# Expert weights split into high and low parts: the low part written over the raw weights, rings of six groups instead of four, splits up to four groups ahead

**Profiler page.** How to read it: one execution, slowest core, us unless ns; L and a number is a source line. 1 busy time by engine, 2 the same in 40 slices (tenths; PEclk the granted TensorE clock), 3 DMA queues, 4 the chain that set the end, 5 groups by cost and what they waited for, 6 DMA issues and landing times.

```text
span 123.6 us, 1923 instructions; the slowest of 8 cores (121.4 to 123.6 us)
## 1 busy us (share of the span) xinstructions
PE 113.3 (92%) x607; PEld 79.7 (64%) x612; DVE 76.4 (62%) x197; ACT 70.7 (57%) x127; POOL 28.9 (23%) x41
## 2 busy tenths in 40 slices
PE   6989999898999799999999999969983999999990
PEld 2534566354545478888888898425862787888880
DVE  0464678445997637965956865848589077953401
ACT  4059336384766099395585775787890197572210
POOL 8511903070443000040421412400013021421000
PEclk9999999999999999999999999999998699999999
DMA  3899939999529980005999999999800000000001
GB/s 107 156 302 314 326 107 287 343 345 355 192 36 318 219 278 8 0 0 178 277 268 293 306 294 313 325 316 362 296 11 0 0 0 0 5 5 0 0 0 42
DMA packets 6786, 21.58 MB, mean 175 GB/s; under 512 B 884, under 2 KB 1784, under 8 KB 6776
## 3 DMA queue, kind: packets, MB, share of 16 engines
q1 hardware_dynamic: 6632, 21.32, 55.9%
q10 hardware_dynamic: 144, 0.13, 0.3%
HBM read 21.32 MB, written 0.13 MB: 174 GB/s over the span
## 4 chain that ended last, share of the span: by engine, by line
PE 84%; DVE 5%; issue 4%; ACT 4%; ACTq 0%; DVEq 0%
PE ps L889 27%; PE ps L910 18%; PE ps L689 12%; PE ps L735 7%; PE ps L899 5%; PE ps L767 4%; PE ps L750 2%; PE ps L703 2%; DVE neg_max L524 1%; ACT L486 1%; ACT w_hi L364 1%; PE ps L780 1%; PE ps L856 1%; DVE x L641 1%; PE ps L793 1%
## 5 line engine op out<-in xcount | busy, mean ns | idle before, releaser
L290 POOL TENSOR_TENSOR w_lo<-raw,w_hi 128x512 fp32r<-128x512 f32 x19 | 24.4, 1288 | 80.7 <-ACT w_hi L364 66.7
L290 DVE TENSOR_TENSOR w_lo<-raw,w_hi 128x512 fp32r<-128x512 f32 x33 | 26.3, 834 | 6.9 <-ACT w_hi L364 6.8
L364 ACT ACTIVATE w_hi<-raw 128x512 fp32r<-128x512 f32 x48 | 27.8, 623 | 0.0
L910 PE MATMUL ps<-w_down,unitT 128*128 128x256 f32 (+1 forms) x104 | 24.5, 380 | 0.0
L689 PE MATMUL ps<-zeros 128*128 128x512 bf16 x66 | 21.2, 416 | 2.4 <-DVE zeros L538 1.2
L628 DVE SCALAR_TENSOR_TENSOR arena<-arena,rout,ps 128x96 f32<-128x96 f32 (+12 forms) x59 | 15.2, 325 | 11.4 <-ACT arena L445 9.5
L889 PE MATMUL ps<-w_hi,hT_hi 128*128 128x512 f32 (+1 forms) x52 | 18.6, 439 | 2.5 <-issue 2.4
L910 PEld LDWEIGHTS ps<-w_down,unitT 128*128 128x128 f32 (+1 forms) x104 | 18.8, 190 | 2.4 <-issue 0.3
L524 DVE TENSOR_REDUCE neg_max<-ps 128x2 f32<-128x512 f32 x16 | 11.1, 693 | 9.6 <-PE ps L735 9.6
L889 PE MATMUL ps<-w_lo,hT_hi 128*128 128x512 f32 (+1 forms) x52 | 16.5, 399 | 0.0
L889 PE MATMUL ps<-w_hi,hT_lo 128*128 128x512 f32 (+1 forms) x52 | 16.5, 399 | 0.0
(11 more groups left out here) (149 smaller groups left out, 107.7 us busy)
## 6 DMA issues: line engine op xcount, KB each, us to landing
raw<-in_weights SPq DMA_DIRECT2D x26, 512.0 KB, 8.3
w_down<-in_weights SPq DMA_DIRECT2D x13, 512.0 KB, 7.9
late<-in_late SPq DMA_DIRECT2D x1, 242.0 KB, 3.7
gather<-in_gather SPq DMA_DIRECT2D x1, 144.0 KB, 10.3
proj<-in_proj ACTq DMA_DIRECT2D x1, 131.0 KB, 2.8
x<-in_x SPq DMA_DIRECT2D x1, 128.0 KB, 2.6
mem<-in_mem SPq DMA_DIRECT2D x1, 128.0 KB, 2.7
out_x<-x SPq DMA_DIRECT2D x1, 128.0 KB, 1.9
```

The costliest lines, as they stand in the source:

```text
L290: eng.tensor_tensor(piece("lo", j, p), piece("raw", j, p), piece("hi", j, p).bitcast(F32), ALU.subtract).then_inc(lo_done[who], 1)
L364: high = Splitter(act, "A", lambda o, i: act.activation(o, i, ACT.Copy))
L910: m = pe.matmul(ps_acc, unitT[0:n, j % 2, u], w_down[0:n, j % DOWN_RING, w], start=(j == first and c == 0), stop=(j == last and c == chunk ...
```

**Starting point.**

| | before |
|---|---|
| time, median of 3 | 125.31 us (125.28 to 125.44) |
| the profiled execution's own time | 125.38 us |
| span of its slowest core (core 2) | 123.6 us |
| spans and clocks of the other cores | 121.4 us at a granted clock of 1.000 (core 5); 122.4 to 123.4 us at 0.985 or 0.986 (the rest) |
| busy on core 2 | PE 113.3 us, DVE 76.4, ACT 70.7, POOL 28.9 |
| 52 to 79 us (most of the first expert layer) | PE busy 27.00 of 27.00 us, ACT 19.05, DVE 18.85 |
| 94.70 to 98.01 us | PE busy 3.31 of 3.31 us, granted clock 0.51 |
| raw blocks of group 9 | issued on the DMA queue at 66.12 us |
| 98.01 to 121.30 us | PE busy 22.72 of 23.29 us, granted clock 1.00 |

**Reference program.**

```python
def reference(x, ctx, ...):                                  # x: 8 x 128 x 256
    x = x + xattn0(layernorm(x), ctx, ...)                   # 16 heads of 8
    x = x + ffn0(layernorm(x), ...)                          # 16 experts of 176 units, top 4, and a shared one of 704
    x = x + xattn1(layernorm(x), ctx, mask)                  # one head, keys and values are ctx
    x = x + ffn1(layernorm(x), ...)                          # 32 experts of 96 units, top 8
    return x

def ffn(h, ...):
    comb = top_k_of_softmax(h @ router_w.T)
    g = einsum('nh,ehi->eni', h, w_gate)
    u = einsum('nh,ehi->eni', h, w_up)
    y = einsum('eni,eih->enh', silu(g) * u, w_down)
    return einsum('enh,ne->nh', y, comb)                     # ffn0 adds the gated shared expert
```

**Modification.** The low parts get the addresses of the raw blocks, so that each low piece overwrites the raw piece it was made from. What this frees makes the rings six groups long. A load now waits until TensorE has used the block of the group six back, instead of a split; a split waits for its load alone. The points up to which the engines split are moved: up to four groups ahead within a layer (three before), and up to three groups of the second layer between the layers (two before, with 2.25 and 2.75 at two later points that fall away). Nothing is computed differently.

```diff
--- before.py
+++ after.py
@@ -45,7 +45,7 @@
 SPLIT_BLOCKS = 2
 PIECE = BLOCK // HALVES
 PIECES = SPLIT_BLOCKS * HALVES
-RAW, RING, DOWN_RING = 4, 4, 6
+RING, DOWN_RING = 6, 6
 PROBS = 8
 WARM_START, WARM_PROJ, WARM_HEAD, WARM_LATE = 9, (2, 2, 3), (2, 2, 2, 3, 2, 2, 2, 2, 2), 2
 WARM_NORM, WARM_SPLIT, WARM_COPY, WARM_EXP = (7, 2, 1), 2, 1, 2
@@ -76,9 +76,10 @@
 
 EARLY_GROUPS = 2
 EARLY_HIGH = {0: 0.25, 1: 0.5, 4: 0.75, 7: 1, 9: 1.25, 11: 1.5, 13: 1.75, 16: 2}
-AHEAD_HIGH, AHEAD_LOW = (3.75, 2.75), (3.25, 2.25)
-AHEAD_SILU = (3.25, 3.25)
-LEAD = 3
+AHEAD_HIGH, AHEAD_LOW = 3.75, 3.25
+AHEAD_SILU = 4
+LEAD = 4
+BETWEEN = 3
 HIGH_BY = lambda j, p: "V" if j == EARLY_GROUPS else "A"
 LOW_BY = lambda j, p: "P" if j < EARLY_GROUPS or p == PIECES - 1 else "V"
 
@@ -135,9 +136,10 @@
         def sem(name):
             return ctx.enter_context(nc.semaphore(name))
 
-        raw = sb("raw", [P, RAW, SPLIT_BLOCKS, BLOCK])
+        raw_at = -(-nc.sbuf_base // 32) * 32
+        raw = sb("raw", [P, RING, SPLIT_BLOCKS, BLOCK])
         w_hi = sb("w_hi", [P, RING, SPLIT_BLOCKS, BLOCK], F32R)
-        w_lo = sb("w_lo", [P, RING, SPLIT_BLOCKS, BLOCK], F32R)
+        w_lo = nc.alloc_sbuf_tensor_at("w_lo", [P, RING, SPLIT_BLOCKS, BLOCK], F32R, offset=raw_at)
         w_down = sb("w_down", [P, DOWN_RING, BLOCK])
         x = sb("x", [P, D])
         mem = sb("mem", [P, D])
@@ -206,7 +208,7 @@
         ps_acc = ps[3][:, 0:D]
 
         LD = {n: sem("ld_" + n) for n in ("x", "mem", "proj", "sel", "late", "mask_row", "mask_u8", "gather")}
-        ld_w = [[sem(f"ld_w{r}_{b}") for b in range(SPLIT_BLOCKS)] for r in range(RAW)]
+        ld_w = [[sem(f"ld_w{r}_{b}") for b in range(SPLIT_BLOCKS)] for r in range(RING)]
         ld_down = [sem(f"ld_down{r}") for r in range(DOWN_RING)]
         st_out = sem("st_out")
         pool_chain, dve_chain = sem("pool_chain"), sem("dve_chain")
@@ -263,16 +265,13 @@
 
         def piece(t, j, p, n=1):
 
-            ring = {"raw": RAW}.get(t, RING)
             b, half = divmod(p, HALVES)
             src = {"raw": raw, "hi": w_hi, "lo": w_lo}[t]
-            return src[:, j % ring, b, half * PIECE:(half + n) * PIECE]
+            return src[:, j % RING, b, half * PIECE:(half + n) * PIECE]
 
         def wait_piece(eng, j, p):
 
-            eng.wait_ge(ld_w[j % RAW][p // HALVES], 16 * (j // RAW + 1))
-            if j >= RING:
-                eng.wait_ge(F["gu"[p // HALVES]], j - RING + 1)
+            eng.wait_ge(ld_w[j % RING][p // HALVES], 16 * (j // RING + 1))
 
         def split(eng, who, copy):
 
@@ -315,10 +314,10 @@
             sp.dma_start(mask_in[0:P:SLOT, :], a["mask_row"]).then_inc(LD["mask_row"], 16)
             sp.dma_start(late[:, :], a["late"]).then_inc(LD["late"], 16)
             for j in range(GROUPS):
-                if j >= RAW:
-                    wait_split(sp, j - RAW, PIECES - 1)
                 for b in range(SPLIT_BLOCKS):
-                    sp.dma_start(raw[:, j % RAW, b, :], a["weights"][j, :, b, :]).then_inc(ld_w[j % RAW][b], 16)
+                    if j >= RING:
+                        sp.wait_ge(F["gu"[b]], j - RING + 1)
+                    sp.dma_start(raw[:, j % RING, b, :], a["weights"][j, :, b, :]).then_inc(ld_w[j % RING][b], 16)
                 if j >= DOWN_RING:
                     sp.wait_ge(F["down"], j - DOWN_RING + 1)
                 sp.dma_start(w_down[:, j % DOWN_RING, :], a["weights"][j, :, SPLIT_BLOCKS, :]).then_inc(ld_down[j % DOWN_RING], 16)
@@ -453,7 +452,7 @@
             def experts(first, last):
                 silu(first)
                 silu(first + 1)
-                high.until(first + AHEAD_SILU[first > 0])
+                high.until(first + AHEAD_SILU)
                 for j in range(first, last + 1):
                     units_out(j)
                     if j + 2 <= last:
@@ -464,12 +463,12 @@
             features(1, R[0])
             root(1)
             act.preload_act_table(ACT.Exp)
-            high.until(AHEAD_HIGH[0])
+            high.until(AHEAD_HIGH)
             router(0, R[0])
             act.preload_act_table(ACT.Silu)
             experts(0, G0 - 1)
 
-            high.until(G0 + 2)
+            high.until(G0 + BETWEEN)
             act.preload_act_table(ACT.Sqrt)
             root(2)
             act.preload_act_table(ACT.Exp)
@@ -477,11 +476,9 @@
             act.activation(att[:, :], ps[4][:, 0:P], ACT.Exp, bias=rcol[:, 0:1], scale=by_scale[:, 0:1],
                            accum_out=rcol[:, 1:2]).then_inc(B["exp"], 1)
             act.preload_act_table(ACT.Sqrt)
-            high.until(G0 + 2.25)
             features(3, R[1])
             root(3)
             act.preload_act_table(ACT.Exp)
-            high.until(G0 + AHEAD_HIGH[1])
             router(1, R[1])
             act.preload_act_table(ACT.Silu)
             experts(G0, GROUPS - 1)
@@ -636,7 +633,7 @@
                     low.until(j + LEAD + 0.5)
                     gated(j + 2)
                     low.until(j + LEAD + 1)
-                low.until(last + 3)
+                low.until(last + 1 + BETWEEN)
                 dve.wait_ge(F["down"], last + 1)
                 return dve.tensor_tensor(x[:, :], x[:, :], ps_acc, ALU.add)
 
@@ -646,7 +643,7 @@
             moments(1, x)
             by_deviation(1)
             features(1, R[0])
-            low.until(AHEAD_LOW[0])
+            low.until(AHEAD_LOW)
             router(0, R[0])
             experts(0, G0 - 1, 0).then_inc(B["x_added"], 1)
 
@@ -677,7 +674,6 @@
             link(dve.scalar_tensor_tensor(x[:, :], ps[5][:, D:2 * D], rcol[:, 3:4], x[:, :], ALU.mult, ALU.add))
             features(3, R[1])
             by_deviation(3)
-            low.until(G0 + AHEAD_LOW[1])
             router(1, R[1])
             experts(G0, GROUPS - 1, 1).then_inc(R[1]["x_added"], 1)
```

**Effect.** The kernel now needs 3.4% less time.

| | before | after |
|---|---|---|
| time, median of 4 | 125.33 us (125.28 to 125.44) | 121.03 us (120.98 to 121.37) |
| ratio to before | | 0.9662, 95% interval 0.9643 to 0.9681 |
| span of the slowest core | 123.6 us | 119.2 us |
| spans of all cores, profiled execution | 121.4 to 123.6 us | 118.7 to 119.2 us |
| granted clock of the cores | 0.985 to 1.000 | 0.997 to 1.000 |

A forecast was written before the change was run, and what follows sets the result against it. TensorE was taken to bound the kernel, except where it waits for group 9 at the second expert layer's start. Idle 2.37, slow matmuls 1.52 and slow transposes 0.24 us, together 4.13, go: 121.2 us, between 120.4 and 123.2.

The forecast's parts named there:

- The sum: Start of the second expert layer: idle 2.37, slow matmuls 1.52 and slow transposes 0.24 us go, 4.13 us together.
- Which half of the change does it: End of the first layer: rings of six groups let group 9 be split there, ScalarE's four pieces at 76.08 us.
- One more group of splits in the first layer falls into idle time of ScalarE and VectorE: Layer 0: one more group of splits adds nothing, as each engine has 8 us idle of 27.
- Group 10 is split by 96 us: Second expert layer: group 10 has until about 97.7 us and should be split by 96.
- The clock: After group 9's wait: granted clock 0.51, six matmuls take 2.90 us against 1.38, four transposes 0.68 against 0.44; this goes.
- The strongest rival: Layer 0 pieces or group 9's late load hold TensorE over 2 us, clock falls, group 10 waits: 126.2 us; slower 0.05.

**Why the prediction was right, and two steps that it had wrong.**

The main cause of the measured outcome: group 9, the third of the second expert layer, is split before that layer starts, so TensorE no longer stops for its low parts. That removes 2.37 us of idle time and the half clock that followed it on the slowest core (1.76 us). With a second small wait on group 10 (0.31 us) it makes 4.4 us of the span; the time fell from 125.33 to 121.03 us. With the new splitting points on the old buffers the kernel took 121.33 us; with the new buffers and the old points 125.36 us, as before.

- **The sum.** Predicted were 2.37 us of idle time, 1.52 us of slow matmuls and 0.24 us of slow transposes, 4.13 us together, and 121.2 us. The traces show the up block of group 9 starting 4.10 us earlier. What the sum left out is group 10: before the change its up block waited too, 0.06 us and 1.64 us for matmuls that otherwise take 1.38, and this went as well.
- **Which half of the change does it.** The prediction put the early split of group 9 down to the rings of six. That step was wrong; by luck the forecast did not suffer, as it was for both halves together. The old rings of four allow it: the place of group 9 is that of group 5, which TensorE had used by 68.4 us, and the split runs at 76 us. The buffers alone gave a ratio of 1.0007 (0.9992 to 1.0022), the new splitting points alone 0.9688 (0.9674 to 0.9703).
- **One more group of splits in the first layer falls into idle time of ScalarE and VectorE.** Right. In the first layer VectorE's busy time rose from 18.85 to 21.17 us of 27 and ScalarE's from 19.05 to 20.45, and TensorE stayed busy for all 27.00 us. It holds only as the lead within the layer is four groups. With a lead of three, and still three groups between the layers, both groups are split in front of the second attention, and the kernel took 126.59 us.
- **Group 10 is split by 96 us.** This step was wrong, without a cost. VectorE had its three pieces by then, but the last low piece, which GpSimd makes, took from 93.97 to 98.04 us, 4.07 us instead of 1.27. TensorE needs it for the up block of group 10, whose matmuls begin at 98.97 us, so 0.93 us were left. Where one group fewer is split between the layers, the same kind of piece is late (4.70 us) and TensorE waits 0.58 us for it, after 2.96 us for group 9; that kernel took 126.72 to 128.28 us.
- **The clock.** That the half clock behind the wait needs the idle time is shown: with nine matmuls of zeros in the wait the clock stayed at 1.00 there on all eight cores. The idle time does not always bring it: all eight cores of the kernel before waited 2.28 to 2.40 us, and three of them kept 1.00. The prediction did not treat the clock between the layers. There, at 79 to 88 us, it falls on some cores of several of these kernels, among them two of the kernel before (0.81) and none in the profile after. Where it falls there it costs about 1 us: of the kernel before, cores with this fall had spans of 122.4 and 122.5 us, the one core with neither fall 121.4, and the other five 123.2 to 123.6.
- **The strongest rival**, pieces in front of silu and the gated products that hold TensorE up in the first layer, or a late load of group 9, did not come about: TensorE's 27.00 us of 27 show the first, and the second is ruled out as ScalarE begins group 9 at 76.13 us, where it began group 8 before (76.08 us).

It is open what decides on which core the clock falls between the layers, and whether the 0.30 us between the whole change and its points alone comes from more than such falls: the two intervals overlap. It was not tried whether the lead of four alone, with two groups between the layers, would work on the old buffers.

**What to carry to other kernels.**

When an engine stops at the start of a stage for something that another engine prepares, ask first whether the preparation can stand earlier in that engine's program, in idle time of the stage before; look up in the trace whether the buffer's place is free by then, before making buffers longer. Move as much work out of the end of the stage as you move in: here the split of one more group was free only because the group before it moved too. And price a wait of TensorE with the slow matmuls behind it, on each core, since the slowest core sets the time.

**What the runs showed of the hardware.**

**Low pieces of VectorE and GpSimd keep each other waiting.** A subtraction of 128x512 with both inputs in SBUF takes 1.27 us on GpSimd and 0.69 us on VectorE when each is alone. In the kernel after, the timeline of GpSimd has three in a row, the first of them while VectorE makes five:

```profile
93.97 8.40 POOL L289 TENSOR_TENSOR w_lo<-raw,w_hi 128x512 fp32r<-128x512 f32 x3 [14.09 <-ACT w_hi L363]
```

The view of the tile gives the duration of the first alone (ns: least, median, most):

```profile
L289 POOL TENSOR_TENSOR w_lo<-raw,w_hi x1: 4068/4068/4068, 94.0 to 94.0; 128x512 fp32r<-128x512 f32 x1
```

GpSimd's piece ends at 98.04 us, 1.14 us after VectorE's run of 3.09 us that began at 93.81. It seems to have stood still for nearly all of the run: 4.07 less 1.27 is 2.80 us, of 2.93 us in which the two overlap. VectorE waits in turn where GpSimd begins first, as in the kernel before:

```profile
73.61 1.27 POOL L290 TENSOR_TENSOR w_lo<-raw,w_hi 128x512 fp32r<-128x512 f32 x1 [3.42 <-ACT w_hi L364]
...
73.64 1.78 DVE L290 TENSOR_TENSOR w_lo<-raw,w_hi 128x512 fp32r<-128x512 f32 x1
```

The Trainium skill, on the page "SBUF — State Buffer", says in the section "Who interferes with whom" that a VectorE instruction with two inputs in SBUF contends with a GpSimd instruction that reads SBUF. In the section "SBUF: two separate sides" of that page the Trainium skill says that whichever of the two starts first holds the shared pair of ports for the whole instruction while the other is blocked. The trace agrees on the second pair (0.69 us became 1.78, which is 1.1 us more, and GpSimd's piece has 1.24 us to go when VectorE's starts). On the first pair the wait is longer than one instruction of 0.69 us: it lasts over VectorE's run of five.

**The clock of TensorE.** After the idle 2.37 us of the kernel before, the granted clock is 0.51 at 94.70 to 98.01 us, the lower of its two levels (1.2 of 2.4 GHz), and pairs of matmuls take 1.05 us instead of 0.62. Core 5 of the same execution had a wait of 2.28 us at that point and no fall, and its span was 121.4 us. Cores 6 and 7 waited 2.38 and 2.40 us and had no fall there either; their granted clock had been 0.81 between the layers. Nearly the same wait thus cost 2 us more on core 2 than on core 5, and a sum that takes only the idle time from the trace of core 2 is too small by 1.76 us.
